# Finished expert tiles scattered to token order by GpSimd, in place of a gather in the tail

## The diff under test

A tag of four values is put behind each row of x that is scattered by expert (target row, second choice). For each routed tile VectorE compares the tag's second choice with the tile's expert and makes the target rows; GpSimd scatters the finished tile to these rows in token order, out of a ring of 28 tiles. The tail loads by plain DMAs on SyncE's queue, and the tail's residual addition is on GpSimd. The table of gather rows and its making are gone. Unfilled rows of tiles carry a large target and go to spare rows behind the tokens.

```diff
-        xs_d = nc.dram_tensor("xs_scratch", [ROWS, D], F32).ap()
-        ys_d = nc.dram_tensor("ys_scratch", [RT * P, D], F32).ap()
+        xs_d = nc.dram_tensor("xs_scratch", [ROWS, DX], F32).ap()          # DX = D + 4
+        yt_d = nc.dram_tensor("yt_scratch", [TOPK * (TOK + LANES * P), D], F32).ap()
...
             def scatter(s):                                                # pool_a
                 need(pool, S["pos_ready"], s // BATCH + 1)
                 need(pool, S["xn2_ready"], B * (s + 1))
+                pool.tensor_copy(xn2[s % XB][:, :, D:D + 2], tag_all[:, s]).then_inc(S["tag_ready"], 1)
+                need(pool, S["tag_ready"], s + 1)
...
                     due(sp, T["xtT_done"], 1, t, 1)                        # sync_b
-                    sp.dma_start(xt[t.side][:, :], xs_d[bass.ds(row, P), :]).then_inc(xt_loaded[t.side], 16)
+                    need(sp, T["dest_ready"], min(t.index + 1, T0) - EARLY)
+                    width = DX if is_routed(u) else D
+                    sp.dma_start(xt[t.side][:, 0:width], xs_d[bass.ds(row, P), 0:width]).then_inc(xt_loaded[t.side], 16)
...
-                    sp.dma_start(ys_d[bass.ds((u.index - EARLY) * P, P), :], yo[u.side][:, :])\
-                      .then_inc(yo_stored[u.side], 16)
+                c = step_at(t + 2)
+                if c:
+                    if c.index == 0:
+                        for j in range(RT - LANES, RT):
+                            need_rows(sp, j)
+                    due(sp, U["mix2"], B, c + -2, B)
+                    sp.dma_start(ya[c.side].rearrange("p b k d -> p b (k d)"), yt_by_step[c.index])\
+                      .then_inc(ya_loaded[c.side], 16)
...
-                        due_dma(act, yo_stored, u + -(EARLY + 2))          # scalar_b
-                        dst = yo[u.side][:, :]
+                        need_rows(act, u.index - EARLY - RING)
+                        dst = ysh[:, EARLY + (u.index - EARLY) % RING, :]
...
-            beside = [tiles_of_experts, expert_of_tiles, rows_of_tiles, rows_of_choices]
+            beside = [tiles_of_experts, expert_of_tiles, rows_of_tiles]    # vector_b
...
-                if step_at(t + -2):
-                    residual(step_at(t + -2))
+                u = t + 1
+                if is_tile(u) and is_routed(u):
+                    e = expert_of(dve, u)
+                    due_dma(dve, xt_loaded, u)
+                    j = u.index - EARLY
+                    need(dve, T["dest_ready"], j)
+                    V.tensor_tensor(second[:, :], xt[u.side][:, D + 1:D + 2], iota9[:, e], ALU.is_equal)\
+                     .then_inc(T["second_ready"], 1)
+                    need(dve, T["second_ready"], j + 1)
+                    V.scalar_tensor_tensor(dest[:, j:j + 1], xt[u.side][:, D:D + 1], spare[:, j % LANES:j % LANES + 1],
+                                           second[:, :], ALU.min, ALU.add).then_inc(T["dest_ready"], 1)
...
-            def gather(c):                                                 # pool_c
-                ...
+            def scatter(t):
+                j = t.index - EARLY
+                due(pool, T["yo_ready"], 1, t, 1)
+                need(pool, T["dest_ready"], j + 1)
+                need_rows(pool, j - LANES)
+                settle(pool)
+                pool.indirect_dma_start(yt_d[:, :], bass.IndirectOffsetOnAxis(ap=dest[:, j:j + 1], axis=0),
+                                        ysh[:, EARLY + j % RING, :], None).then_inc(yt_stored[j % LANES], 16)
...
+            def residual(c):
+                due(pool, U["lnc_ready"], B, c, B)
+                due_dma(pool, x1_loaded, c)
+                x_ = x1c[:, :, c.index, :]
+                pool.tensor_tensor(x_, lnc[c.side][:, :, :], x_, ALU.add).then_inc(U["oc_ready"], 1)
...
+            for t in range(EARLY, T0):
+                scatter(Step.of(t))
             for c in range(C):
                 rstd(Step.of(c))
-                if c + 2 < C:
-                    gather(Step.of(c + 2))
+                if c > 0:
+                    residual(Step.of(c - 1))
+            residual(Step.of(C - 1))
```

More of the change, by code:

```diff
@@ L85, in sandwich_kernel @@
     VW = 3 * DH
+    DX = D + 4
+    RING, LANES = 28, 4
     NT = ST + RT
@@ L114, in sandwich_kernel @@
         wts_all = sb("wts_all", [P, C, B, TOPK])
-        pos_all = sb("pos_all", [P, C, B * TOPK], U32)
         wmax = sb("wmax", [P, 2, NE])
@@ L118, in sandwich_kernel @@
         tab = sb("tab", [1, 2, RT], I32)
-        choice_all = sb("choice_all", [P, C, B * TOPK])
-        place_all = sb("place_all", [P, C, B * TOPK])
-        iota8 = sb("iota8", [P, E])
+        iota9 = sb("iota9", [P, NE])
+        iota8 = iota9[:, 1:NE]
         capoff = sb("capoff", [P, E])
@@ L125, in sandwich_kernel @@
         pad_row = sb("pad_row", [P, E], U32)
-        zrow = sb("zrow", [P, D])
+        zrow = sb("zrow", [P, DX])
+        spare = sb("spare", [P, LANES])
         tile_f = sb("tile_f", [1, RT])
@@ L202, in sandwich_kernel @@
         x1 = [sa(f"x1_{n}", [P, B, D]) for n in range(2)]
-        xn2 = [sa(f"xn2_{n}", [P, B, D]) for n in range(XB)]
+        xn2_all = sa("xn2_all", [P, XB, B, DX])
+        xn2 = [xn2_all[:, n] for n in range(XB)]
         xn2T = sa("xn2T", [P, KC, B * P])
@@ L212, in sandwich_kernel @@
         slot = sa("slot", [P, E, NB])
+        choice_all = sa("choice_all", [P, C, B * TOPK])
+        place_all = sa("place_all", [P, C, B * TOPK])
+        tag_all = sa("tag_all", [P, C, B, 2])
         posi = sa("posi", [P, C, B * TOPK], U32)
@@ L228, in sandwich_kernel @@
                  " rstdo_ready ln_ready x1_ready x1_stats rstd2_ready xn2_ready xn2T_done xn2T_ready gate_done"
-                 " lg_ready top_ready chosen_ready prefix_done slot_ready pos_ready").split()
+                 " lg_ready top_ready chosen_ready prefix_done slot_ready pos_ready tag_ready").split()
         S = {n: sem(n) for n in names}
-        CONSTANTS = 16
+        CONSTANTS = 20
         VINIT = 12
@@ L250, in sandwich_kernel @@
         s_wpart = sem("s_wmax_parts")
-        s_place = sem("s_place")
         s_dv, s_ew = sem("s_dv"), sem("s_ew")
@@ L256, in sandwich_kernel @@
         x1_by_step = x1_d.rearrange("(b c p) d -> c p b d", b=B, p=P)
-        xs_by_step = xs_d[SHARED:SHARED + TOK, :].rearrange("(b c p) d -> c p b d", b=B, p=P)
+        xs_by_step = xs_d[SHARED:SHARED + TOK, 0:D].rearrange("(b c p) d -> c p b d", b=B, p=P)
         def settle(eng):
@@ L352, in store_xn2 @@
                 need(sp, S["xn2_ready"], B * (s + 1))
-                sp.dma_start(xs_by_step[s], xn2[s % XB][:, :, :]).then_inc(xs_stored[s % XB], 16)
+                sp.dma_start(xs_by_step[s], xn2[s % XB][:, :, 0:D]).then_inc(xs_stored[s % XB], 16)
             load_x(0)
@@ L452, in norm_x1 @@
                 need(act, S["xn2T_done"], s - XB + 1)
-                normalise(xn2[s % XB], [x1[s % 2][:, b, :] for b in range(B)], rs2[s % 2], sh2[s % 2], "xn2_ready")
+                normalise(xn2[s % XB][:, :, 0:D], [x1[s % 2][:, b, :] for b in range(B)], rs2[s % 2], sh2[s % 2], "xn2_ready")
             def turn_y(s):
@@ L521, in pool_a @@
                                     base=DH - 1, pattern=[[DH, GH]], channel_multiplier=-1))
-            link(pool.iota(iota8[:, :], pattern=[[1, E]], base=0, channel_multiplier=0,
+            link(pool.iota(iota9[:, :], pattern=[[1, NE]], base=-1, channel_multiplier=0,
                            allow_small_or_imprecise_dtypes=True))
@@ L530, in pool_a @@
             link(pool.memset(zrow[:, :], 0.0))
+            link(pool.memset(zrow[:, D:D + 1], float(2 ** 20)))
+            link(pool.iota(spare[:, :], pattern=[[TOPK * P, LANES]], base=TOPK * TOK, channel_multiplier=TOPK,
+                           allow_small_or_imprecise_dtypes=True))
+            link(pool.iota(tag_all[:, :, :, 0], pattern=[[TOPK * P, C], [TOPK * SEQ, B]], base=0, channel_multiplier=TOPK,
+                           allow_small_or_imprecise_dtypes=True))
+            link(pool.memset(xn2_all[:, :, :, D + 2:DX], 0.0))
             assert made[0] == CONSTANTS
@@ L954, in choose @@
                               mi[:, steps, :, 0:TOPK].rearrange("p c b k -> p (c b) k")).then_inc(rt, 1)
-                need(dve, rt, 6 * q + 1)
+                need(dve, rt, 7 * q + 1)
+                V.tensor_copy(tag_all[:, steps, :, 1], choice_all[:, steps, :].rearrange("p c (b k) -> p c b k", k=TOPK)[:, :, :, 1])\
+                 .then_inc(rt, 1)
                 need(dve, S["pos_ready"], q)
@@ L963, in choose @@
                 V.tensor_copy(chosen[:, :, 0:1], before[:, :, NB:NB + 1]).then_inc(rt, 1)
-                need(dve, rt, 6 * q + 2)
+                need(dve, rt, 7 * q + 3)
                 V.tensor_tensor(chosen[:, :, 1:NB + 1], oh[:, :, 0, :].rearrange("p n e -> p e n"),
                                 oh[:, :, 1, :].rearrange("p n e -> p e n"), ALU.add).then_inc(rt, 1)
-                need(dve, rt, 6 * q + 4)
```

(81 more changed lines are left out.)

## The computation

```
x = x + layernorm(attn(layernorm(x)))      # gated linear attention, 16 heads; x is (2, 2048, 256) float32
x = x + layernorm(ffn(layernorm(x)))

ffn(x):                                    # 8 experts, the best 2 of each token, and one shared expert
    top_v, top_i = top_k(x @ gate_w, 2)
    w   = softmax over the chosen two, 0 elsewhere
    out = sum_e w[e] * swiglu(x, ew1[e], ew2[e], ew3[e])
    out = out + swiglu(x, sw1, sw2, sw3)   # swiglu: (silu(x@w1) * (x@w2)) @ w3, hidden size 512
```

## Where the time went without the edit

| | |
|---|---|
| median of 3 runs | 894.67 us (894.33 to 907.92) |
| profiled execution, its own time | 902.2 us |
| its span in the trace | 900.4 us |
| mean granted TensorE clock | 0.952 of full |
| busy: PE, DVE, ACT, POOL | 787.0, 567.4, 422.6, 407.5 us |
| 64 gathers of the tail on POOL (L1494) | 64.5 us busy, 1008 ns each |
| chain that ended last | PE 42%, POOL 7%, issue 5%, DVE 3% |

### Its profile

One profiled execution on the slowest core, in us unless ns is written; L12 is line 12 of the kernel. 1 busy time (PEld: TensorE's weight loads), 2 busy tenths in 40 slices (PEclk: granted clock), 3 DMA queues, 4 the chain that ended last, 5 costly groups with the idle time before them and its releaser, 6 DMA issues.

```text
span 900.4 us, 24375 instructions
## 1 busy us (share of the span) xinstructions
PE 787.0 (87%) x8205; PEld 553.6 (61%) x8205; DVE 567.4 (63%) x1195; ACT 422.6 (47%) x811; POOL 407.5 (45%) x436
## 2 busy tenths in 40 slices
PE   5699888899999964469999999999999999997872
PEld 5477776677777752236666666666666666654542
DVE  5899899797889963279733333333333333367885
ACT  4465566475656632024444444444444444444452
POOL 4023337675867675750299992000000000247783
PEclk9899999899999995779999999999999999999996
DMA  7423333354443456534112211111111112235664
GB/s 234 119 62 102 84 86 112 104 153 110 137 138 97 135 187 228 197 112 146 45 54 60 60 60 54 60 59 60 60 60 60 55 60 61 83 99 173 202 189 134
DMA packets 71383, 96.57 MB, mean 107 GB/s; under 512 B 8800, under 2 KB 58080, under 8 KB 71264
## 3 DMA queue, kind: packets, MB, share of 16 engines
q1 hardware_dynamic: 58560, 68.78, 26.1%
q0 software_dynamic: 6528, 17.83, 6.1%
q10 hardware_dynamic: 6176, 8.40, 2.9%
HBM read 63.25 MB, written 31.72 MB: 105 GB/s over the span
## 4 chain that ended last, share of the span: by engine, by line
PE 42%; POOL 7%; issue 5%; DVE 3%; another core or an unknown queue 3%; DMA 2%; ACT 1%; SPq 0%; POOLq 0%; ACTq 0%; DVEq 0%
PE bank L1230 23%; PE bank L1240 11%; POOL ya L1494 6%; PE bank L1221 4%; PE bank L1215 2%; DMA xt<-xs_scratch 1%; POOL rsc L1500 1%; DVE tb L1352 1%; DMA ya<-ys_scratch,pos_all 0%; PE bank L734 0%; SPq L1151 0%; DVE tb L1351 0%; PE bank L744 0%; ACT yo L1304 0%
## 5 line engine op out<-in xcount | busy, mean ns | idle before, releaser
L1230 PE MATMUL bank<-W,xh 128*128 (+1 forms) x832 | 253.9, 388 | 26.8 <-DVE xl L1436 22.9
L1429 DVE TENSOR_TENSOR gl<-bank,gh 128x512 f16<-128x512 f32 x104 | 71.8, 690 | 178.7 <-ACT gh L1280 173.2
L1494 POOL DMA_INDIRECT ya<-ys_scratch,pos_all x64 | 64.5, 1008 | 251.5 <-DMA ys_scratch<-yo 234.1
L1230 PE MATMUL bank<-W,xl 128*128 (+1 forms) x416 | 160.4, 386 | 0.0
L1240 PE MATMUL bank<-W,gh 128*128 (+1 forms) x832 | 143.6, 275 | 0.0
L1230 PEld LDWEIGHTS bank<-W,xh 128*128 128x128 f16 x832 | 81.2, 99 | 87.3 <-DVE xl L1436 27.7
L1447 DVE SCALAR_TENSOR_TENSOR gg<-sl,w_scale,bank 128x512 f32<-128x512 f32 x104 | 77.6, 747 | 67.1 <-PE bank L1230 49.8
L1240 PE MATMUL bank<-W,gl 128*128 (+1 forms) x416 | 114.2, 275 | 0.0
L561 POOL DMA_INDIRECT xs_scratch<-xn,posi x64 | 91.1, 1424 | 31.5 <-issue 19.3
L1240 PEld LDWEIGHTS bank<-W,gh 128*128 128x128 f16 x832 | 82.1, 99 | 32.2 <-issue 0.6
L1280 ACT ACTIVATE gh<-bank 128x512 f16<-128x512 f32 x104 | 62.1, 597 | 81.2 <-PE bank L1221 59.0
(11 more groups left out here) (176 smaller groups left out, 1289.2 us busy)
## 6 DMA issues: line engine op xcount, KB each, us to landing
W<-gate_scratch SPq DMA_DIRECT2D x64, 256.0 KB
xt<-xs_scratch SPq DMA_DIRECT2D x104, 128.0 KB
ys_scratch<-yo SPq DMA_DIRECT2D x72, 128.0 KB, 1.7
W<-in_L_ffn_ew_dram ACTq DMA_DIRECT2D x15, 512.0 KB, 4.2
W<-in_L_ffn_ew_dram SPq DMA_DIRECT2D x9, 512.0 KB, 8.4
x_in<-in_L_attn_x_dram SPq DMA_DIRECT2D x16, 256.0 KB, 3.7
x_scratch<-x SPq DMA_DIRECT2D x16, 256.0 KB
xs_scratch<-xn SPq DMA_DIRECT2D x16, 256.0 KB, 3.1
```

The source lines that it names most:

```text
L1230: last = mm(dst[t.side][:, :], a[t.side][:, k, :], W16[:, e, m, s, k * H:(k + 1) * H], start=(n == 0), stop=(n == 3 * KC - 1))
L1429: V.tensor_tensor(gl[u.side][:, :, :].rearrange("p c t -> p (c t)"), pGT[:, :], gh[u.side][:, :, :].rearrange("p c t -> p (c t)"), ALU.sub ...
L1494: pool.indirect_dma_start(ya[c.side][b][k][:, :], None, ys_d[:, :], bass.IndirectOffsetOnAxis(ap=pos_all[:, c.index, n:n + 1], axis=0)).th ...
```

## Measured

The edit cost 4.0% of the run time.

The changed kernel takes 934.08 us (median of 10 runs, 926.48 to 944.34) against 896.36 us before (10 runs, 893.72 to 909.75): a ratio of 1.040, with a 95% interval of 1.035 to 1.045. It is slower by some 36 us. Its profiled execution has a span of 934.7 us.

A forecast was written before the change was run, and what follows sets the result against it. TensorE was taken to bound the middle (4.55 us a tile) and GpSimd's gathers the tail. 895 + 53 for held operations - 10 for the tail = 938 us, with 8 in 10 between 906 and 953 us.

The forecast's parts named there:

- Both operations are held in each tile, 9.6 us a tile, 53 us in all.: Routed tiles beside GpSimd's split of seven experts: each tile's two small VectorE operations wait for two GpSimd operations; 53 us more.
- The scatters come after the split and cost no tile time.: After the experts' split GpSimd scatters finished tiles from a ring deep enough for it; claimed cost: no tile time.
- The tail gains 10 us.: Tail without gathers: a step waits for TensorE or VectorE's mixing, 0.6 us less each, about 10 us over 16 steps.

## Afterwards

### Why the prediction was right, and where it was not

The prediction was slower, 938 us; measured were 934.08 us. Its main cause is the measured one: **two tiny VectorE operations per routed tile, with all operands in SBUF, are held while GpSimd splits weights in SBUF.** Put alone into the kernel before, with the tile load's wait for them, they made it slower by 4.4% (939.48 us); the whole change costs 4.0%. Taken out of the change, with the target rows from a fixed table, they brought it back to 903.59 us, and cutting GpSimd's operations in three, with all else kept, to 906.85 us. One such operation, on one value per partition, took 6.05 us beside a GpSimd operation of 6.00 us, and 0.22 us elsewhere. The page "SBUF — State Buffer" of the Trainium skill, section "Who interferes with whom", states that a VectorE instruction with two SBUF inputs contends with a GpSimd instruction that reads SBUF, and that the ports they share are an exclusive lock: whoever issues first holds them for the whole instruction. The trace agrees with the lock: the held operation ends 0.02 us after GpSimd's. It doesn't bear out who is first: by the starts that the trace gives, that operation of VectorE (461.37) was 0.03 us ahead of GpSimd's (461.40), and it was held all the same.

It could be seen beforehand. In the kernel before, two such operations in the making of a table ended within 0.08 us of the ends of GpSimd's operations. The next ones of the same table and size, with GpSimd idle, took 0.18 to 0.22 us. Operations with one operand in PSUM took their usual 0.69, 0.42 and 0.74 us just ahead, with GpSimd at work.

Point by point:

- *Both operations are held in each tile, 9.6 us a tile, 53 us in all.* The rate was mis-sized: while the seven experts are split, 13 tiles pass in 100.5 us, 7.7 us a tile. In five of the seven the second operation of one tile in two gets through in the gap of 0.13 us between GpSimd's first operation and its cast. The operations alone cost 44.0 us in the 18 tiles around the split.
- *The scatters come after the split and cost no tile time.* This step failed. The whole change lost 54.8 us in those 18 tiles, 10.8 more than the operations alone; there 12 scatters that had gathered are issued in a row from 525 to 540 us, and one tile takes 14.5 us. Without the small operations 22 gathered, and one tile took 29.2 us; with these scatters spread between the experts' splits that stall was gone, and the ratio to the kernel before fell from 1.006 to 0.989. A free GpSimd was taken for an engine that disturbs nobody.
- *The tail gains 10 us.* This step failed: from tile 84 to the end it took 135.0 us before and 134.5 us after. The gathers are gone, but the plain loads that replace them, named in the prediction and given no price of their own, stand in SyncE's queue ahead of the tile load, which lands 4.5 us after its issue. Issued behind it they gave back 7.3 us in the tail's tiles (96.6 us in place of 103.9). Another 3.8 us were lost behind the last tile. There a small VectorE operation of the normalisation took up to 1.22 us (at most 0.19 before) beside GpSimd's residual addition, which looks like the same hold; that these 3.8 us are all due to it wasn't tried.
- *Not predicted:* 14.2 us less in the first twelve tiles. The copy of the tag breaks up a row of 24 scatters in which the other engines stood still; the same pause alone made the kernel before faster by 1.5% (887.65 us). That all of the 14.2 us come from it was not tried in the changed kernel.

So that the total came within 4 us is in part luck: 53 us came together from 44 and 10.8, and the tail's missing 10 us were made up by 14 us elsewhere.

### What to carry to other kernels

Before a small operation is put on VectorE beside a long GpSimd operation, look at where its operands lie: with all of them in SBUF its price can be the rest of GpSimd's operation (up to 6.05 us here) and not its own 0.2 us, and the second of a chain can pay again. The same GpSimd work in pieces of 2 us cost these tiles almost nothing (83.9 us for 18 of them, 82.0 us without the small operations) where pieces of up to 6 us cost some 50 (135.3 us). And unbroken rows of GpSimd's indirect transfers should be kept short by putting other work between them: rows of four cost about 1 us here, a row of 12 some 10 us, one of 22 some 25 us.

### What the runs showed that was not expected

While GpSimd issued 12, 22 and 24 scatters back to back at 1.27 us each, in three kernels, the other engines came to a stop that no semaphore of the core explains: 11.9, 15.7 and 18.3 us for ScalarE, and in one of them single matmuls 1.4 us apart on TensorE. In the kernel before, a copy of 0.2 us with a wait of 0.8 us ahead of every four scatters of x took 17.6 us out of the first twelve tiles (84.3 to 66.7 us). The runs show that the unbroken row does it. Why is left open. One guess is that the engines then lack instructions: bodies are unrolled, so code is loaded all the time (125 packets and 1.6 MB on two instruction queues in the profile after). The page "Runtime: NRT & Kernel Launch" of the Trainium skill, section "Instruction fetch mechanics", has each engine stream its code in 16 KiB blocks through a DMA queue of its own, at a cost that is mostly hidden; 1.16 MB in 71 packets on one of the queues agree with the size. The trace doesn't settle it: in the 29.2 us of the longest tile these queues recorded a single packet, of 8 KiB, where the 29 us ahead had five, and it took 0.53 us (0.31 to 0.92 us for packets of this size in that run). Few packets can be the cause of a stop or its result.
